# A routed mixture of experts on one core: tile loops written out, and where biases and router weights are applied

## What was changed

The shared expert's output bias was added by a PE product of 64x128 by 64x512 at the head of each group's down product (its operands made by DVE and ACT). It is now added once to the eight private output biases, by DVE, at the end of step 16 of stage one; the routed parts then carry it. Of a tile, the multiplication by the rows' weights goes from ACT, in the step of t2 between its two units, to the end of DVE's step of t1. The steps of the tiles are written out in straight code with constant waits on every engine, SP's loads too. What is left out of the diff declares and drops names, drops two memsets and the ACT and DVE steps that made the bias operands.

```diff
@@ -284,11 +282,9 @@
                     sp.dma_start(bias_f[p:p + 1, :], gb.rearrange("(a n) -> a n", a=1)).then_inc(s_const_in, 16)
             def load_b2():
-                for p in (0, 32):
-                    sp.dma_start(b2_f[p:p + 1, :], b2s.rearrange("(a d) -> a d", a=1)).then_inc(s_b2_in, 16)
-
+                sp.dma_start(b2_shared[:, :], b2s.rearrange("(a d) -> a d", a=1).to_broadcast([128, D])).then_inc(s_b2_in, 16)
                 sp.dma_start(b2_private, b2p.rearrange("(a e) d -> a e d", a=1).to_broadcast([128, EXPERTS, D])).then_inc(
-                    s_b2_private_in, 16)
+                    s_b2_in, 16)
             def load_weights(n):
...
@@ -358,7 +354,7 @@
                 wait_apart(sp, (t_y_b, t.number - 3))
                 sp.dma_start(w2_words[:, t.slot4, :], w_words[:, bass.ds(at + F, F + D)]).then_inc(s_w2_in[t.slot4], 16)
-            sp.wait_ge(s_b2_private_in, 16)
+            sp.wait_ge(s_b2_sum, 1)
             for n in range(2):
                 load_w2(Tile(0, n), slice(n, n + 1))
             for n in range(3):
...
@@ -369,12 +365,7 @@
                 load_rows(Tile(0, n), slice(n, n + 1))
             for n in range(2, 4):
                 load_w2(Tile(0, n), slice(n, n + 1))
-            with sp.Fori(1, TILES // 4) as k:
-                for v in range(4):
-                    t = Tile(k, v)
-                    load_rows(t, bass.ds(t.number, 1))
-                    load_w2(t, bass.ds(t.number, 1))
-            for n in range(TILES // 4 * 4, TILES):
+            for n in range(4, TILES):
                 load_rows(Tile(0, n), slice(n, n + 1))
                 load_w2(Tile(0, n), slice(n, n + 1))
...
@@ -410,23 +401,17 @@
-        def tile_steps(eng, step):
+        def tile_steps(step):
             def tiles(t):
                 return [Tile(0, t - n) if 0 <= t - n < TILES else None for n in range(4)]
-            for t in range(8):
-                step(*tiles(t))
-            with eng.Fori(1, TILES // 8) as k:
-                for v in range(8):
-                    step(*(Tile(k * 2, v - n) for n in range(4)))
-            for t in range(TILES // 8 * 8, TILES + 3):
+            for t in range(TILES + 3):
                 step(*tiles(t))
         @block.gpsimd
         def _(pool):
             wait = waiter(pool)
-            pool.memset(bias_f[:, :], 0.0)
-            pool.memset(b2_f[:, :], 0.0).then_inc(s_rows_zero, 1)
+            pool.memset(bias_f[:, :], 0.0).then_inc(s_rows_zero, 1)
             pool.memset(gap[:, :], 0.0).then_inc(s_gap_zero, 1)
             pool.memset(ident32[:, :], 0.0)
             pool.memset(ident16[:, :], 0.0)
...
@@ -661,19 +639,10 @@
                 if t0:
                     unit(0)
-                if t2:
-
-                    wait(t_y_b, t2.done)
-                    wait(s_y_out[t2.slot], t2.half * 32)
-                    wait(t_meta, t2.done)
-                    for a in range(2):
-                        last = act.activation(y[:, t2.slot, a, :], y_b[:, t2.slot, a, :], ACT.Copy,
-                                              scale=meta[:, t2.slot4, a, 0:1])
-                    last.then_inc(t_y, 1)
                 if t0:
                     unit(1)
-            tile_steps(act, tile_step)
+            tile_steps(tile_step)
             out_v = out.rearrange("b n d -> n b d")
...
@@ -732,19 +701,14 @@
             def down(g, u):
                 if not g:
                     return
+                if u == 0 and first(g):
+                    pe.wait_ge(s_w_in[0], 48)
                 if u == 0:
-                    if first(g):
-                        pe.wait_ge(s_w_in[0], 48)
-                        pe.wait_ge(s_b2_lo, 1)
                     wait(s_y, g.number)
-
-                    pe.matmul(bank_y(0), out_gain[:, :],
-                              b2_16[:, :].rearrange("p (a d) -> p a d", a=1).to_broadcast([64, J, D]), start=True, stop=False,
-                              skip_group_check=True)
                 wait(s_gelu, g.number * C + u + 1)
                 for j in range(J):
                     mm = pe.matmul(bank_y(0)[:, j * D:(j + 1) * D], h_s[:, g.slot, u, j * NODES:(j + 1) * NODES],
-                                   w2_s[:, u, :], start=False, stop=u == C - 1, skip_group_check=True)
+                                   w2_s[:, u, :], start=u == 0 and j == 0, stop=u == C - 1, skip_group_check=True)
                 if u == C - 1:
                     mm.then_inc(s_down, 1)
...
@@ -918,7 +882,7 @@
                                                start=c == 0 and m == 0, stop=c == C - 1 and m == 2)
                     mm.then_inc(t_down, 1)
-            tile_steps(pe, tile_step)
+            tile_steps(tile_step)
         @block.vector
...
@@ -943,15 +907,6 @@
             def low_router():
                 dve.wait_ge(s_wr_hi, 1)
                 dve.tensor_tensor(wr16[:, 1, :], banks[:, 2, 0:EXPERTS], wr16[:, 0, :], ALU.subtract).then_inc(s_wr_lo, 1)
-
-            def scale_b2():
-                dve.wait_ge(s_b2_in, 32)
-                dve.tensor_scalar(b2_f[:, :], b2_f[:, :], BS, None, ALU.mult).then_inc(s_b2_scaled, 1)
-
-            def low_b2():
-
-                dve.wait_ge(s_b2_hi, 1)
-                dve.tensor_tensor(b2_16[32:33, :], b2_f[32:33, :], b2_16[32:33, :], ALU.subtract).then_inc(s_b2_lo, 1)
             def sum_weights(n):
                 dve.wait_ge(s_shift, n + 1)
...
@@ -972,6 +927,13 @@
                 dve.wait_ge(s_w1hi, n + 1)
                 dve.tensor_tensor(w16[:, at + F:at + 2 * F], w_shift[:, :], w16[:, at:at + F],
                                   ALU.subtract).then_inc(s_w1lo, 1)
+
+            def add_shared_b2():
+
+                dve.wait_ge(s_b2_in, 32)
+                dve.tensor_tensor(b2_private, b2_private,
+                                  b2_shared[:, :].rearrange("p (a d) -> p a d", a=1).to_broadcast([128, EXPERTS, D]),
+                                  ALU.add).then_inc(s_b2_sum, 1)
             def make_table():
...
@@ -1321,10 +1283,8 @@
                 if i - 1 in WEIGHT_STEPS:
                     w1_low(WEIGHT_STEPS.index(i - 1))
                 x_low(g[1])
-                if i == 2:
-                    scale_b2()
-                if i == 4:
-                    low_b2()
+                if i == GROUPS:
+                    add_shared_b2()
             stats_of_x(Group(0))
             moments_of_x(Group(0))
...
@@ -1357,8 +1317,17 @@
                                              op0=ALU.mult, op1=ALU.add).then_inc(t_y_b, 1)
                 if t0:
                     low(1)
-
-            tile_steps(dve, tile_step)
+                if t1:
+
+                    wait(t_y_b, t1.done)
+                    wait(s_y_out[t1.slot], t1.half * 32)
+                    wait(t_meta, t1.done)
+                    for a in range(2):
+                        last = dve.tensor_scalar(y[:, t1.slot, a, :], y_b[:, t1.slot, a, :], meta[:, t1.slot4, a, 0:1], None,
+                                                 ALU.mult)
+                    last.then_inc(t_y, 1)
+
+            tile_steps(tile_step)
             def add_routed(b):
                 wait(s_part_sum, b.done)
```

More of the change, by code:

```diff
@@ L121, in build @@
         bias_gain = sb("bias_gain", [64, 128], F16)
-        out_gain = sb("out_gain", [64, 128], F16)
         bias_rows = sb("bias_rows", [64, D], F16)
@@ L133, in build @@
         wr16 = sb("wr16", [128, 2, EXPERTS], F16)
-        b2_f, b2_16 = sb("b2_f", [64, D]), sb("b2_16", [64, D], F16)
+        b2_shared = sb("b2_shared", [128, D])
         w_in = sb("w_in", [128, 2, 2, F])
@@ L203, in bank_y @@
             return banks[:, 6 + slot, :]
-        s_const_in, s_b2_in, s_b2_private_in = sem("const_loaded"), sem("b2_loaded"), sem("private_b2_loaded")
+        s_const_in, s_b2_in, s_b2_sum = sem("const_loaded"), sem("b2_loaded"), sem("b2_summed")
         s_w_in = [sem(f"w_loaded{n}") for n in range(2)]
@@ L220, in build @@
         (s_zero, s_rows_zero, s_cpool, s_pad, s_shift, s_w1sum, s_w1hi, s_w1lo, s_w2hi, s_w2lo, s_wr_shift,
-         s_wr_hi, s_wr_lo, s_gb_scaled, s_gb_hi, s_gb_lo, s_b2_scaled, s_b2_hi, s_b2_lo) = (sem(n) for n in (
+         s_wr_hi, s_wr_lo, s_gb_scaled, s_gb_hi, s_gb_lo) = (sem(n) for n in (
              "zeroed", "bias_rows_zeroed", "pool_constants", "padding_ready", "w1_shift", "w1_sum", "w1_high", "w1_low", "w2_high",
-             "w2_low", "wr_shift_s", "wr_high", "wr_low", "gb_scaled", "gb_high", "gb_low",
-             "b2_scaled", "b2_high", "b2_low"))
+             "w2_low", "wr_shift_s", "wr_high", "wr_low", "gb_scaled", "gb_high", "gb_low"))
         (s_adj_turned, s_adjT, s_z, s_zT, s_g, s_x2, s_stats1, s_mom1, s_stats2, s_mom2, s_xs, s_hi, s_lo,
@@ L436, in _ @@
             pool.memset(bias_gain[:, :], 1.0 / BS)
-            pool.memset(out_gain[:, :], 1.0 / BS)
             pool.memset(half_power[:, :, :], -0.5)
@@ L512, in tile_step @@
```

(7 more changed lines are left out.)

## What the kernel has to compute

```python
x = x + gnn(layernorm(x), adj, weight, bias)        # adj @ (x @ weight) + bias
t = layernorm(x)
shared = gelu(t @ W1s + b1s) @ W2s + b2s            # 128 -> 512 -> 128
rw = softmax(t @ Wr); topw, topi = top_k(rw, 2); topw = topw / sum(topw)
mask = sum(one_hot(topi, 8) * topw[..., None], axis=-2)
h = gelu(einsum('bsd,edf->bsef', t, W1p) + b1p)
priv = einsum('bsef,efd->bsed', h, W2p) + b2p
x = x + shared + einsum('bsed,bse->bsd', priv, mask)
```

## Baseline

| | before |
|---|---|
| Median time | 477.69 us |
| Profiled execution | 478.13 us, span 476.4 us |
| PE busy, share of the span | 400.5 us (84%) |
| DVE busy | 325.9 us (68%) |
| ACT busy | 325.0 us (68%) |
| POOL busy | 316.3 us (66%) |
| 60 to 200 us: PE, DVE, ACT, POOL busy of 140 us | 138.1, 113.7, 87.9, 102.6 us |
| 230 to 430 us: PE, DVE, ACT, POOL busy of 200 us | 191.8, 137.6, 186.3, 140.3 us |
| Granted PE clock in both stretches | 1.00 |
| DMA engines' busy share, 60 to 200 and 230 to 430 us | 0.42, 0.56 |
| DVE, y_b of a tile (L1353, 128x256) | 425 ns |
| PE waiting for a tile's rows, 230 to 430 us | 4.4 us in 4 waits |

### Its profile

How to read it: one execution, slowest core, us unless ns; L and a number is a source line. 1 busy time by engine, 2 the same in 40 slices (tenths; PEclk the granted TensorE clock), 3 DMA queues, 4 the chain that set the end, 5 groups by cost and what they waited for, 6 DMA issues and landing times.

```text
span 476.4 us, 15245 instructions
## 1 busy us (share of the span) xinstructions
PE 400.5 (84%) x4319; PEld 335.1 (70%) x4320; DVE 325.9 (68%) x1223; ACT 325.0 (68%) x672; POOL 316.3 (66%) x393
## 2 busy tenths in 40 slices
PE   3768999999999999969989999999999998891000
PEld 3555777778777768758878888888888887790000
DVE  3689988889889777146666777777767676571432
ACT  2446767767676755249889999999999998891000
POOL 7257677677776777607666777776777667684664
PEclk9978999999999999989999999999999999996555
DMA  7839252552524712535555555555665555632998
GB/s 209 232 92 291 75 140 77 157 138 72 140 74 115 200 51 77 172 111 183 171 188 187 176 193 199 190 199 191 198 199 190 192 181 182 200 125 91 332 374 295
DMA packets 65041, 81.71 MB, mean 172 GB/s; under 512 B 8453, under 2 KB 43657, under 8 KB 65001
## 3 DMA queue, kind: packets, MB, share of 16 engines
q1 hardware_dynamic: 47912, 59.18, 40.4%
q0 software_dynamic: 8640, 17.84, 11.1%
q10 hardware_dynamic: 8448, 4.20, 3.0%
HBM read 33.90 MB, written 24.02 MB: 122 GB/s over the span
## 4 chain that ended last, share of the span: by engine, by line
PE 30%; POOL 24%; issue 20%; DMA 8%; SPq 4%; DVE 3%; ACT 1%; POOLq 1%; ACTq 0%; DVEq 0%
POOL routed_parts L504 15%; PE banks L746 8%; PE banks L728 6%; POOL routed_rows L485 5%; DMA w<-routed_parts 4%; PE banks L901 3%; DMA rows<-routed_rows 3%; PE banks L782 3%; POOL meta L512 2%; PE banks L766 2%; PE banks L916 2%; POOL w L519 1%; SPq L349 1%; PE banks L707 1%; DVE x L1365 1%
## 5 line engine op out<-in xcount | busy, mean ns | idle before, releaser
L504 POOL DMA_INDIRECT routed_parts<-y,meta x142 | 139.6, 983 | 71.6 <-issue 51.3
L485 POOL DMA_INDIRECT routed_rows<-row,slots x128 | 126.0, 984 | 57.4 <-issue 34.8
L1343 DVE SCALAR_TENSOR_TENSOR h<-h 128x512 f16<-128x512 f32 x142 | 99.1, 698 | 50.0 <-ACT h L660 47.3
L901 PE MATMUL banks<-xT,w 128*128 128x256 f16 x852 | 117.9, 276 | 2.9 <-ACT h L657 0.9
L916 PE MATMUL banks<-w_t,h 128*128 128x128 f16 x1704 | 107.2, 219 | 1.2 <-DVE h L1343 1.1
L916 PEld LDWEIGHTS banks<-w_t,h 128*128 128x128 f16 x1704 | 101.0, 98 | 3.5 <-DVE h L1343 1.5
L657 ACT ACTIVATE h<-banks 128x512 f32<-128x512 f32 x142 | 83.0, 585 | 21.0 <-PE banks L901 16.9
L660 ACT ACTIVATE h<-h 128x512 f16<-128x512 f32 x142 | 89.5, 630 | 5.0
L901 PEld LDWEIGHTS banks<-xT,w 128*128 x852 | 74.7, 98 | 18.5 <-issue 7.3
L746 PEld LDWEIGHTS banks<-w_s,h_s 128*128 128x128 f32 x512 | 64.1, 191 | 11.3 <-issue 6.5
L746 PE MATMUL banks<-w_s,h_s 128*128 128x128 f32 x512 | 67.4, 278 | 0.0
(11 more groups left out here) (119 smaller groups left out, 470.9 us busy)
## 6 DMA issues: line engine op xcount, KB each, us to landing
w_t<-w SPq DMA_DIRECT2D x71, 320.0 KB
rows<-routed_rows SPq DMA_DIRECT2D x71, 130.0 KB
w<-routed_parts SPq DMA_DIRECT2D x32, 256.0 KB, 4.6
adj_t<-in_adj SPq DMA_DIRECT2D x16, 256.0 KB, 3.1
out<-x ACTq DMA_DIRECT2D x16, 256.0 KB, 4.7
routed_parts<-y,meta POOLq DMA_INDIRECT x142
b_in<-in_L_ffn_b1p SPq DMA_DIRECT2D x8, 256.0 KB
w_in<-in_L_ffn_W1p SPq DMA_DIRECT2D x8, 256.0 KB
```

The source lines that it names most:

```text
L485: pool.indirect_dma_start(routed, bass.IndirectOffsetOnAxis(ap=slots[:, g.slot3, r, j:j + 1], axis=0), row[:, g.slot3, j, r, :], None).the ...
L504: pool.indirect_dma_start(parts, bass.IndirectOffsetOnAxis(ap=meta32[:, t2.slot4, a, 1:2], axis=0), y[:, t2.slot, a, :], None).then_inc(s_ ...
L901: mm = pe.matmul(banks[:, 4 + u, v * TILE:(v + 1) * TILE], w16_at(at, 0, a, 2 * u + v), xT[:, t0.slot, b, 0:TILE], start=m == 0, stop=m == 2)
L1343: dve.scalar_tensor_tensor(out=h16[:, t0.slot, 1, u, :], in0=h[:, u, :], scalar=HS, in1=h16[:, t0.slot, 0, u, :], op0=ALU.mult, op1=ALU.su ...
```

## Forecast, written ahead of the run

Stage two was taken as bound by ScalarE, with TensorE next; 477.7 - 13.5 (stage two) - 1 (straight code) - 2 (stage one) = 461.2 us, predicted as 461 us, 8 times in 10 between 455 and 467.

## Timing with the edit

New time over old: 0.9879, so faster.

The kernel after takes 471.9 us (median of 20 runs, 469.75 to 478.47), the one before, timed 20 times beside it, 477.72 us (475.64 to 480.62). The ratio is 0.9879, with a 95% interval of 0.9858 to 0.9901: 1.2% or 5.8 us faster, where 461 us had been forecast. The profiled execution took 472.53 us, its span is 470.8 us.

What follows compares the result with a forecast made beforehand.

Steps and rivals of the forecast that it cites:

- the part ahead of stage two: Stage one: dropping the bias product saves at most 6.2 us of TensorE; scatters hold back part, so 2 us counted.
- 3.12 us a tile: Stage two: ScalarE's three groups fill 199.7 of 200 us; moving the scaling away takes 0.69 us, leaving 2.43 us a tile.
- 13.5 us of "0.19 us less, times 71 tiles": Stage two: the gain from each tile taking 2.93 us once the scaling has left ScalarE.
- 2.93 us a tile: Stage two after the change: expected pace, with TensorE next limit at 2.88 us and GpSimd right behind near 2.9 us.
- The 1 to 2 us for straight code: Stage two: straight code may remove another 1 to 2 us of late rows and loop gaps; 1 us entered the sum.
- The way to a slower kernel: Stage two: VectorE's in-order queue stretches a tile to 3.2 us, ending at 481.4 us; chance of slower 0.03.

## Review

### Why the prediction was wrong

**That the kernel gets faster was right, and so was the part ahead of stage two.** 2 us were forecast for the removed bias products, held back by GpSimd's scatters; the first tile came 2.5 us earlier, and in both kernels GpSimd issued the last 20 scatters with only 0.3 us between them. With the straight code and the bias change but no move, the kernel took 474.3 us, a ratio of 0.9955.

**That ScalarE's scaling cost stage two time was right, its 3.12 us a tile was not.** The forecast took ScalarE to be full, since the durations of its three groups add up to 199.7 of 200 us. But successive instructions of ScalarE overlap by some 0.1 us, and the busy time of the window, which counts an overlap once, was 186.3 us of 200. In a run with the scaling on ScalarE and straight code it was busy 2.87 us a tile, the very pace at which TensorE worked. So ScalarE had no slack against TensorE's pace, but was not a limit far above it, and there was little to win by freeing it: with the scaling moved the ratio is 0.9879, with it put back 0.9955, which is 3.6 us. The move is the main cause of the measured gain of 5.8 us. How it gained was not isolated: it changed the engine, and it put the scaling earlier in the pipeline.

**The term that failed is the 13.5 us of "0.19 us less, times 71 tiles".** It rested on TensorE then running at 2.93 us a tile, from one distance of 2.88 us in the trace of before. Measured were 3.06 us a tile over 70 steps, 3.6 us gained. The 2.88 us are what the matmuls need, and not what the tile costs: ahead of each up product TensorE's queue loads the tile's expert from SBUF into a register, and this stood behind the down product's matmuls with the next matmul waiting for it. The pair of tiles that was read is one of the few of the kernel before without the pause (8 of 69 places); that kernel lost 9.4 us in such pauses. In the kernel after 42 of 69 such places lose more than 0.1 us, mostly 0.15. With that load left out (constant weight addresses, all sizes the same) the kernel took 461.3 us, 8.5 us less than the kernel after by the ratios, and TensorE went at 2.87 us for 60 tiles in a row. With the load kept but moved ahead of the down product it took 466.5 us, 3.7 us less by the ratios, with intervals that touch, and no load over 450 ns was followed by a pause. So the register load is the main cause of the shortfall of 10.9 us; the 8.5 us are not its pauses alone, as the waits for rows fell with them from 7.1 to 3.2 us.

**In straight code the load costs this only where it is long.** In the kernel after its median is 567 ns. It starts 0.97 us before the down product's last weight load ends, so part of it is hidden: all 38 loads over 450 ns were followed by a pause of more than 0.1 us, and 4 of the 31 shorter ones. With the scaling put back on ScalarE, and the code still straight, the load stood at the same place with a median of 303 ns, and the pauses were 0.6 us in all; but TensorE waited 13.9 us for rows. So the move took 6.8 us of late rows away and brought 6.6 us of pauses, which the forecast did not have.

**Late rows are the other loss.** TensorE stood 7.1 us for them in the kernel after. VectorE may write one of two output buffers only when the scatter from it has landed, about 4 us after its issue; GpSimd's next scatter, its copy and the load of later rows queue up behind this. With four buffers there were no such waits, and the kernel took 467.8 us; but the pauses grew to 11.0 us, and the gain over the kernel after, 1.5 us by the ratios, is within the intervals. These waits are no fixed price either: with the register load left out and two buffers they were 3.2 us.

**The 1 to 2 us for straight code did not come.** With all loops put back the kernel took 468.9 us, a ratio of 0.9873 against 0.9879. The loops' ends cost 0.3 us in each eighth step, but most other steps took 2.93 us in place of 3.03, and the register load was short there (303 ns against 567 ns), with a pause of only 0.06 us left in most steps. Written-out code is not worse for TensorE by itself: with TensorE's loop alone put back the load took 497 ns in the median and the kernel 475.9 us.

**The way to a slower kernel did not come about.** VectorE's scaling cost 0.48 us a tile, and it kept up with 2.87 us a tile where TensorE ran at that, with the register load left out.

What stays open: why the register load takes 300 ns in some kernels and 580 ns in others. It goes with a scatter that GpSimd has begun 0.1 to 0.2 us earlier, which was read from traces and not isolated. Nor was it isolated by which chain ScalarE's scaling made rows late, and whether the other engine or the earlier place matters.

### What to carry to other kernels

Before a stage's next limit is taken from the shortest distance between two tiles, take the distances of many: what the shortest leaves out may be part of what most tiles cost, here a register load that no busy time shows. Let a queue load the register that a matmul's address needs before a long row of independent matmuls, not behind it; here that was worth 3.7 us, at the edge of the intervals. Take an engine's load from the window's busy time, since durations that are added up count overlaps twice.

### What the runs showed of the hardware

A register load from SBUF on TensorE's queue took 295 to 818 ns in the kernel after, with medians from 303 to 582 ns in the kernels tried. The Trainium skill, "DMA: Bandwidth & Descriptors", section "Latency and other measured facts", gives a floor of about 600 ns for a tensor_load; the trace does not agree, as these loads go down to 295 ns, and the measurement decides.

GpSimd's copy of 128x4 numbers took 0.19 us as a rule in the kernel after. Eleven copies took over 0.3 us, up to 0.71 us, and VectorE's low part (L1303, two inputs in SBUF) ran beside ten of them. VectorE's and GpSimd's instructions at 304.65 us:

```profile
304.65 0.69 DVE L1303 SCALAR_TENSOR_TENSOR h<-h 128x512 f16<-128x512 f32 x1 [0.34 <-ACT h L638]
304.82 0.57 POOL L496 COPY meta<-rows 128x4 int32<-128x4 int32 x1
```

The copy ends at 305.39 us, just behind VectorE's 305.34 us. The Trainium skill, "SBUF — State Buffer", section "SBUF: two separate sides", has a VectorE operation with two inputs in SBUF and a GpSimd operation that reads SBUF share a pair of ports under an exclusive lock, the later one being blocked for the whole of the other. The trace agrees in that the copy ends only behind VectorE's operation (0.57 against 0.19 us). Scatters too took over 1.15 us, mostly 1.25 to 1.5, in place of 0.98 us in 27 of 142 cases of the kernel after, against 2 in the kernel before, 51 with all loops put back and none with four buffers. In the kernel after the low part lay beside these for 0.77 us on average and beside the short ones for 0.44 us; what made them long was not isolated.
